# SyncE fetches the third chunk of 14 lots, row by row, in place of a GpSimd gather

**Trace summary.** How to read it: one execution, slowest core, us unless ns; L and a number is a source line. 1 busy time by engine, 2 the same in 40 slices (tenths; PEclk the granted TensorE clock), 3 DMA queues, 4 the chain that set the end, 5 groups by cost and what they waited for, 6 DMA issues and landing times.

```text
span 2704.1 us, 43485 instructions
## 1 busy us (share of the span) xinstructions
PE 2138.7 (79%) x14027; PEld 1890.5 (70%) x14027; DVE 1256.8 (46%) x3564; ACT 1598.9 (59%) x3885; POOL 1619.0 (60%) x1719
## 2 busy tenths in 40 slices
PE   1556777777787878767878889888998999889798
PEld 1446666666676767656767778787877777777686
DVE  6435556545554655555565542222222223334258
ACT  6425656566675767557666676656566656556450
POOL 2666666656655665665666556666666666666615
PEclk9777888888888889878988899999999999999799
DMA  8334445444553454445455446554545444454448
GB/s 285 106 98 119 124 127 151 122 125 133 156 153 119 145 167 127 128 127 157 137 175 155 143 151 192 171 144 131 145 125 154 127 138 131 125 142 116 121 93 108
DMA packets 339334, 377.91 MB, mean 140 GB/s; under 512 B 219427, under 2 KB 256548, under 8 KB 338980
## 3 DMA queue, kind: packets, MB, share of 16 engines
q0 software_dynamic: 85312, 221.42, 29.4%
q1 hardware_dynamic: 236772, 110.05, 15.1%
q10 hardware_dynamic: 17024, 43.63, 4.4%
HBM read 299.78 MB, written 75.19 MB: 139 GB/s over the span
## 4 chain that ended last, share of the span: by engine, by line
PE 61%; issue 13%; another core or an unknown queue 8%; ACT 8%; DVE 6%; POOL 1%; DVEq 1%; DMA 0%; ACTq 0%; POOLq 0%
PE ps_slot L1642 24%; PE ps_slot L1704 11%; PE ps_proj L1658 10%; PE ps_aux L1704 9%; PE ps_slot L1672 7%; ACT staged_f L1303 2%; ACT gap_f L1353 2%; ACT onehot_f L1361 1%; DVE acc_f L1436 1%; DVE hots_f L1534 1%; DVE hots_f L1531 1%; ACT wide_f L1346 1%; DVE acc_f L1572 1%; PE ps_slot L1749 1%
## 5 line engine op out<-in xcount | busy, mean ns | idle before, releaser
L1125 POOL DMA_INDIRECT rows_f<-table,idxT x1612 | 1532.3, 951 | 935.9 <-issue 398.5
L1642 PE MATMUL ps_slot<-onehot_f,rows_f 128*128 128x128 f32 x6448 | 975.9, 303 | 186.6 <-issue 114.7
L1642 PEld LDWEIGHTS ps_slot<-onehot_f,rows_f 128*128 128x128 f32 x6448 | 908.1, 215 | 227.1 <-issue 181.3
L1303 ACT ACTIVATE staged_f<-ps_slot 128x392 uint8<-128x392 f32 x784 | 349.0, 494 | 495.9 <-remote 252.9
L1353 ACT ACTIVATE gap_f<-iota,keyT 128x128 bf16<-128x128 bf16 x1614 | 526.2, 394 | 5.1 <-PEq L141 2.8
L1531 DVE TENSOR_TENSOR hots_f<-ps_slot,keys_f 128x392 bf16<-128x392 bf16 x784 | 279.0, 356 | 523.9 <-remote 254.3
L1672 PE MATMUL ps_slot<-hots_f 128*128 128x98 bf16 x3136 | 258.7, 223 | 241.7 <-issue 143.1
L1672 PEld LDWEIGHTS ps_slot<-hots_f 128*128 128x128 bf16 x3136 | 211.0, 119 | 291.7 <-issue 260.4
L1361 ACT ACTIVATE onehot_f<-gap_f 128x384 f32<-128x384 bf16 x538 | 276.9, 515 | 229.4 <-remote 154.6
L1658 PE MATMUL ps_proj<-w0t,acc_f 128*128 128x256 f32 x1568 | 365.4, 384 | 17.2 <-issue 13.8
L1436 DVE TENSOR_TENSOR acc_f<-ps_slot,acc_f 128x256 f32 x538 | 227.3, 422 | 324.1 <-remote 172.1
(11 more groups left out here) (164 smaller groups left out, 878.7 us busy)
## 6 DMA issues: line engine op xcount, KB each, us to landing
counts_d<-staged_f ACTq DMA_DIRECT2D x98, 392.0 KB
rows_f<-table,idxT POOLq DMA_INDIRECT x1612
abuf_f<-counts_d SPq DMA_DIRECT2D x57, 320.0 KB
stash_f<-table SPq DMA_DIRECT2D x14, 1280.0 KB
table<-hs_f SPq DMA_DIRECT2D x48, 256.0 KB
xt_f<-in_x_dram SPq DMA_DIRECT2D x48, 128.0 KB
out_dram<-xt_f SPq DMA_DIRECT2D x48, 128.0 KB
xres<-in_x_dram SPq DMA_DIRECT2D x9, 640.0 KB, 14.0
```

The lines of the kernel that those rows point to most:

```text
L1125: eng.indirect_dma_start(rows0[:, k, c, :], None, V["table0"], bass.IndirectOffsetOnAxis(ap=idxT[:, n * LOT + c:n * LOT + c + 1], axis=0)) ...
L1303: eng.activation(staging[:, h % 2, :, (w % HSUB) * SUB:(w % HSUB + 1) * SUB], count_bank(w)[:, 0:SPAN * MW].rearrange("p (d t) -> p t d", ...
L1642: last = eng.matmul(o[:, b * W:(b + 1) * W], rows0[:, k, c, b * P:(b + 1) * P], onehot[:, n % HOTS, c, :], start=(c == 0), stop=(c == chun ...
```

**Old kernel.**

| | before |
|---|---|
| median of 3 runs | 2704.27 us (2702.9 to 2710.68) |
| profiled execution, its own time | 2705.89 us |
| profiled execution, span | 2704.1 us |
| TensorE (PE) busy | 2138.7 us, 79% |
| ScalarE (ACT) busy | 1598.9 us, 59% |
| GpSimd (POOL) busy | 1619.0 us, 60% |
| VectorE (DVE) busy | 1256.8 us, 46% |
| granted TensorE clock | 0.906 of full speed |
| queue of GpSimd's gathers | 85,312 packets, 221.42 MB, 29.4% of 16 engines |
| queue of SyncE's transfers | 236,772 packets, 110.05 MB, 15.1% of 16 engines |

**Reference program.**

```python
# first layer; h = relu(layernorm(x)), 6250 x 256
h_all    = einsum('ni,roi->rno', h, L0_weight)       # 8 relations
msgs     = h_all[edge_type, src]
x        = x + segment_sum(msgs, dst) + L0_bias
# second layer; h = relu(layernorm(x)), loops added to the edges
h        = h @ L1_W
norm     = dinv[src] * dinv[dst]                     # dinv = deg ** -0.5
x        = x + leaky_relu(segment_sum(norm * h[src], dst) + L1_b, 0.2)
```

**Change tried.** Of lots 44, 64, ... 304, fourteen in all, GpSimd gathers only the first two chunks. SyncE loads the 128 source indices of the third chunk into one partition, then, in sixteen steps of eight, reads eight of them into registers and issues eight transfers of one row of 1 KB each, at addresses from the registers, into a buffer of its own with two places. The steps stand in SyncE's order at one step per slot, from 21 slots before the lot to 6 before it. TensorE waits for those rows as well before it sums the lot.

```diff
@@ -45,6 +45,10 @@
 WIDEN_AHEAD = 2
 WIDEN_MOST = 3
 CLEAR_AT = 8
+SYNC_LOTS = tuple(range(44, 312, 20))
+SYNC_SLOTS = 16
+SYNC_AHEAD = 5
+SYNC_STEP = 8
 
 
 class Dims:
@@ -496,7 +500,7 @@
         inside = nc.values_load(n_inside[0:1, 0:1], min_val=0, max_val=E)
         with nc.If(inside == E):
 
-            both_layers(nc, D, dict(table0=table0, table1=table1, x=x, x1_d=x1_d, out=out, idxT=idxT, key=keyT,
+            both_layers(nc, D, dict(src=src, table0=table0, table1=table1, x=x, x1_d=x1_d, out=out, idxT=idxT, key=keyT,
                                     records=records, ends_d=ends_d, startp=startp, offr=offr, iota=iota, iota4=iota4, ident=ident,
                                     identb=identb, ones=ones, w0=w0, w0t=w0t, w1=w1, b0=b0, b1=b1, bias0=bias0,
                                     dinv=dinv, ps_slot=ps_slot, ps_proj=ps_proj, ps_aux=ps_aux))
@@ -856,6 +860,8 @@
         acc = sb("acc", [P, NQ, (WRAP + 1) * P], f32)
         rows = sb("rows", [P, RING0 * LOT * DF], f32)
         rows0 = rows[:, :].rearrange("p (k c d) -> p k c d", c=LOT, d=DF)
+        srows = sb("srows", [P, 2, DF], f32)
+        sidx = sb("sidx", [1, P], i32)
         onehot = sb("onehot", [P, HOTS, LOT, W], f32)
         gap = sb("gap", [P, 2, LOT, W], bf16)
         xt = sb("xt", [P, 2, DF], f32)
@@ -934,6 +940,8 @@
         s_wc = sem("weights_copied")
         s_bias = sem("bias_loaded")
         s_rows = [sem(f"rows{k}") for k in range(RING0)]
+        s_srows = [sem(f"sync_rows{k}") for k in range(4)]
+        s_sidx = sem("sync_indices")
         s_gap = sem("gap")
         s_oh = sem("onehot")
         s_deg = sem("degrees")
@@ -1010,6 +1018,24 @@
             s, i = (0, f) if f < FILLS0 else ((f - FILLS0) // FILLS + 1, (f - FILLS0) % FILLS)
             return min(seg_start(s) + (i + 1) * LOTS_PER_BANK, seg_start(s + 1), PL.nlot)
 
+        def by_gpsimd(n):
+            return chunks_of(n) - (1 if n in SYNC_LOTS else 0)
+
+        def gathers_until(n):
+
+            return sum(by_gpsimd(m) for m in range(n % RING0, n + 1, RING0))
+
+        def rows_home(n, c):
+
+            if c >= by_gpsimd(n):
+                return srows[:, SYNC_LOTS.index(n) % 2, :]
+            return rows0[:, n % RING0, c, :]
+
+        sync_steps = {}
+        for i, lot in enumerate(SYNC_LOTS):
+            for q in range(P // SYNC_STEP):
+                sync_steps.setdefault(lot - SYNC_AHEAD - SYNC_SLOTS + q * SYNC_SLOTS // (P // SYNC_STEP), []).append((i, q))
+
         def lot_part(n):
             a = (n - seg_start(seg_of(n))) % LOTS_PER_BANK * NQ * WIN
             return ps_slot[:, fill_of(n) % LOT_BANKS, a:a + NQ * WIN]
@@ -1121,7 +1147,7 @@
                 k = n % RING0
                 if n >= RING0:
                     eng.wait_ge(s_pe, n - RING0 + 1)
-                for c in range(chunks_of(n)):
+                for c in range(by_gpsimd(n)):
                     eng.indirect_dma_start(rows0[:, k, c, :], None, V["table0"],
                                            bass.IndirectOffsetOnAxis(ap=idxT[:, n * LOT + c:n * LOT + c + 1], axis=0)).then_inc(s_rows[k], 16)
             def add_to_out(k):
@@ -1186,6 +1212,24 @@
                 (h, h_end), (a, end) = D.group[g], D.batch[b]
                 eng.dma_start(counts_of(u), counts_d[h * HALVES:h_end * HALVES, :, a * HW:end * HW].rearrange("h p c -> p h c")).then_inc(s_ab[PL.count_buf[u]], 16)
 
+            def load_indices(i):
+
+                e = (SYNC_LOTS[i] * LOT + LOT - 1) * P
+                eng.dma_start(sidx[:, :], V["src"][e:e + P].rearrange("(o e) -> o e", o=1)).then_inc(s_sidx, 16)
+
+            def load_rows(i, q):
+
+                if q == 0:
+                    eng.wait_ge(s_sidx, 16 * (i + 1))
+                    if i >= 2:
+                        eng.wait_ge(s_pe, SYNC_LOTS[i - 2] + 1)
+                a = q * SYNC_STEP
+                nodes = nc.values_load_multi_w_load_instructions(
+                    sidx[0:1, a:a + SYNC_STEP], engines=(mybir.EngineType.SP,), min_val=0, max_val=D.n - 1,
+                    skip_runtime_bounds_check_because="source nodes lie in 0..n-1, as in the reference's own indexing")[1]
+                for j, node in enumerate(nodes):
+                    eng.dma_start(srows[a + j:a + j + 1, i % 2, :], V["table0"][bass.ds(node, 1), :]).then_inc(s_srows[i % 4], 16)
+
             def move_away():
 
                 eng.wait_ge(s_da, piece_no(PL.moved, 0))
@@ -1251,6 +1295,11 @@
                     load_x(n // LOTS)
                 if n == PL.nlot - 1:
                     load_x(T - 1)
+                for i, lot in enumerate(SYNC_LOTS):
+                    if n == lot - SYNC_AHEAD - SYNC_SLOTS - 3:
+                        load_indices(i)
+                for i, q in sync_steps.get(n, ()):
+                    load_rows(i, q)
                 if n in PL.degree_out:
                     degrees_out(PL.degree_out[n])
                 if n in PL.degree_in:
@@ -1632,14 +1681,17 @@
             def sum_lot(n):
                 o = lot_part(n)
                 k = n % RING0
-                eng.wait_ge(s_rows[k], 16 * (LOT * (n // RING0) + chunks_of(n)))
+                eng.wait_ge(s_rows[k], 16 * gathers_until(n))
+                if n in SYNC_LOTS:
+                    i = SYNC_LOTS.index(n)
+                    eng.wait_ge(s_srows[i % 4], 16 * P * (i // 4 + 1))
                 eng.wait_ge(s_oh, n + 1)
                 f = fill_of(n)
                 if f >= LOT_BANKS:
                     eng.wait_ge(s_acc, lots_until(f - LOT_BANKS))
                 for b in range(NB):
                     for c in range(chunks_of(n)):
-                        last = eng.matmul(o[:, b * W:(b + 1) * W], rows0[:, k, c, b * P:(b + 1) * P], onehot[:, n % HOTS, c, :],
+                        last = eng.matmul(o[:, b * W:(b + 1) * W], rows_home(n, c)[:, b * P:(b + 1) * P], onehot[:, n % HOTS, c, :],
                                           start=(c == 0), stop=(c == chunks_of(n) - 1))
                 last.then_inc(s_pe, 1)
```

**Outcome.** The kernel now needs 5.4% more time.

The kernel became slower: 2851.93 us median (2838.62 to 2858.9, 9 runs) against 2704.37 us (10 runs), a ratio of 1.0535, 95% interval 1.0514 to 1.0555. That is 147.6 us more. The prediction had 2705 us and a range from 2694 to 2745 us.

What follows compares the result with a forecast made beforehand. It took TensorE to be held by counting, evacuation and VectorE's additions, not by gathered rows, with GpSimd having slack. The sum was 2704 - 0 + 1 = 2705 us, 8 times in 10 between 2694 and 2745 us.

Steps and rivals of the forecast that it cites:

- A row costs 0.4 to 0.6 us, SyncE keeps up: On SyncE, register loads and address arithmetic included: 8 rows take 3 to 5 us of a 4.69 us slot, 128 rows 51 to 77 us.
- The budget: On SyncE: 128 rows must fit in the 94 us between two changed lots, which allows 0.73 us a row.
- the rival: SyncE needs 0.8 us a row, 1434 us against about 1315 us; end near 2820 us; no chance of its own given.
- slower by over 0.3%: Whole kernel: the outcome of a time more than 0.3% above the one before, given a chance of 0.33.
- The 94 us taken for a stretch of 20 lots: Time between two changed lots, at a mean of 4.69 us a lot from the first gather to the last.
- Some count loads come a little late, 0 to 5 us: On SyncE and the DMA engines: late count loads and crowding by small transfers together cost 0 to 5 us.
- TensorE is not held up by rows: On TensorE, about 200 to 1550 us: listed waits are for counting, evacuation and VectorE's additions, none for GpSimd or row transfers.
- so the gathers removed are worth about 0 us: On GpSimd: the time saved falls into its waits for TensorE to free a ring slot; about 0 us leaves the path.
- the 17 us of GpSimd's time: On GpSimd: the 14 gathers removed, at 1.25 us each, free 17 us of its time.

**Why the prediction was wrong.**

**The main cause of the measured 147.6 us is that SyncE ran out of time.** Each of the 1792 rows cost it 0.84 us (1507 us from the first to the last), and it could no longer send for stored counts when ScalarE needed them. SyncE's share of the chain that ended last went from nothing to 25% of the span. With the rows fetched but TensorE using a gather in their place the kernel still took 2869.94 us. With as many transfers at fixed addresses, one instruction a row and about 0.30 us each in a burst, it took 2729.43 us, and SyncE was no longer listed in that chain. Against the kernel before on its chip that is 20.8 us of loss in place of 147.6, so 127 us belong to addressing the rows by registers (two register instructions a row and an index load for eight, which were not parted) on an engine that this fills. Some 31 us (20.8 and the 10.6 us that the missing gathers give, if the two simply add) belong to the transfers and their issue.

**"A row costs 0.4 to 0.6 us, SyncE keeps up": this step failed.** It was the mis-sized term; what was measured is 0.84 us. The estimate fits only where nothing disturbs SyncE: in a stretch without gathers 16 rows with an index load between them took 7.72 us, 0.48 us each. Beside gathers the register instructions, whose medians are 37 and 29 ns, at times took over 1 us, idle gaps stood between instructions, and 56 rows took 41.33 us, 0.74 us each. With a third of the gathers a burst of 48 rows took 24.56 us, 0.51 us each, close to the undisturbed price. The estimate was taken from two static issues 0.36 us apart, a single undisturbed place in the trace.

**The budget and the rival were about right.** The prediction allowed 0.73 us a row, and named as the strongest way to be wrong a price of 0.8 us, at which the lots are tied to SyncE and the end comes near 2820 us. That happened, at 0.84 us. It got too little chance: all of "slower by over 0.3%" had 0.33, and 2820 us lay outside the range. The 94 us taken for a stretch of 20 lots, from the mean pace of the whole run, were a little short: before the change the one-hots of lots 44 and 304 start at 293.8 and 1550.1 us, 96.6 us for each of the 13 stretches between them.

The Trainium skill, on its page "Perfetto Trace Analysis", section "What 'DMA-bound' means", counts the issuing engine's own track, when it is solid with DMA slices, as one of the places where a kernel is DMA-bound, apart from the 16 DMA engines. The trace agrees in part: between 578.06 and 619.39 us SyncE does nothing but address and issue rows, while the DMA engines are busy for a share of 0.32 from 578 to 620 us. But its track is not solid with DMA slices; they cover 11.5 of the 41.33 us, and index loads, register instructions and gaps between them the rest.

**"Some count loads come a little late, 0 to 5 us": the mechanism was right, the size wrong by more than an order.** ScalarE's waits for stored counts rose from 16.2 to 167.8 us. The evacuation of new counts stands behind such a wait in ScalarE's program order. In one case followed through the trace ScalarE waited 19.14 us for stored counts and TensorE 18.32 us for ScalarE, and in sum TensorE's waits for evacuation rose from 79.0 us to 224.3 us.

**"TensorE is not held up by rows" held; "so the gathers removed are worth about 0 us" did not.** With the fourteen gathers left out and nothing in their place the kernel took 2697.51 us, 10.6 us less (7 to 14 by the interval), of the 17 us of GpSimd's time. With 640 gathers fewer it took 2408.21 us, about 300 us less, although SyncE still fetched its rows. The prediction looked for waits on GpSimd or on the rows, and there are next to none. It passed over the 137.4 us for which TensorE idled before its counting with nothing visible to end it. With 640 gathers fewer that idle time over the whole span fell from 143.1 to 4.2 us, and the waits of ScalarE's and VectorE's counting work whose end the profile can't name fell from 252.9 to 13.8 us and from 254.3 to 9.4 us. So the gathers go with stalls of the counting work on three engines; how is not settled, as no experiment told their issue from their traffic. GpSimd's slack was smaller than it was read, too: of the 935.9 us of idle time around the gathers 398.5 us are pauses of 0.30 us between one gather and the next.

**What to carry to other kernels.**

Price an engine that only issues by the time from the first to the last of its instructions at the place where they will stand, beside the same neighbours, and not by the shortest spacing found in the trace. An in-order issuing engine has two budgets, the period of its work and the window in which a burst must be done; when either is overrun, what suffers is whatever stands behind in its order, here a fetch that the new work had nothing to do with. One instruction a row in place of three, with no index load, was worth 127 us here. A wait list that never names an engine doesn't clear it: idle time that nothing visible ended can be its doing, and leaving some of its work out shows it.

**What the runs showed of the hardware that was not expected.**

- In the changed kernel's trace, register instructions on SyncE, 37 and 29 ns at the median, took up to 1367 and 1406 ns. VectorE's own register instructions in the same trace stayed between 46 and 64 ns (L1485, 200 to 1250 us), so the stall is not one of all engines. From one row's issue to the next within a step of eight it took 0.91 us on average when a gather had started less than 1 us before (833 cases), 0.53 us at 1 to 2 us (304), and 0.44 us later than that (431). With the index loads inside the burst, a row cost 0.48 us with no gather beside it (16 rows), 0.51 us in a burst beside one a lot, 0.74 us in a burst beside two or three a lot, so one gather a lot disturbed SyncE little. Whether it is GpSimd's issue or the gathers' traffic that does it was not separated.
- Reading eight indices into registers took 719 ns at the median (x224). The Trainium skill, on its page "DMA: Bandwidth & Descriptors", section "Latency and other measured facts", gives such a load a floor of about 600 ns. The trace agrees in the median; shorter readings, down to 3 ns, follow a stall or a gap just ahead of them.
- A gather that the chain of waits never names still costs: 0.76 us each by leaving out fourteen, about 0.47 us each by leaving out 640 (300 / 640), where SyncE's rows ran beside, with their own cost in the time, and at a granted TensorE clock of 0.938 in place of 0.906.
